# Another merge order for the stages of four batches, with the PSUM banks given out along it

## What was changed

`MERGE` is replaced by another list, of 852 entries instead of 882, and `PLACES` by another string of bank numbers along the new order. The stages of each batch, their own order within the batch, the batches of each slot, and the instructions of every stage stay as they are. The lists are cut here to their ends:

```diff
 MERGE = (
-    (1, 2), (0, 2), (3, 2), (0, 1), (1, 1), (3, 2), (1, 1), (0, 1), (3, 1), (2, 2), (1, 1), (3, 1), (1, 1), (2, 1), (0, 2), (2, 2),
-    (1, 2), (0, 1), (1, 2), (3, 4), (1, 1), (3, 1), (1, 1), (0, 1), (3, 1), (1, 1), (3, 2), (2, 1), (0, 3), (1, 3), (2, 1), (1, 4),
...
-    (2, 2), (1, 1), (0, 2), (2, 1), (1, 1), (3, 1), (2, 2), (1, 1), (3, 3), (1, 1), (2, 2), (1, 1), (2, 1), (1, 2), (2, 2), (0, 1),
-    (2, 1), (1, 3),
+    (1, 2), (3, 2), (2, 2), (1, 1), (0, 2), (2, 1), (3, 1), (0, 1), (2, 1), (0, 1), (1, 1), (3, 1), (2, 2), (3, 2), (1, 2), (0, 1),
+    (3, 2), (1, 1), (3, 2), (0, 1), (3, 4), (1, 2), (3, 1), (0, 1), (3, 3), (0, 2), (1, 2), (0, 1), (1, 1), (3, 2), (0, 1), (1, 1),
...
+    (2, 2), (3, 1), (1, 1), (3, 1), (2, 1), (3, 1), (1, 2), (2, 1), (3, 2), (1, 1), (0, 1), (2, 1), (3, 1), (2, 1), (1, 1), (2, 1),
+    (1, 1), (2, 1), (1, 3), (2, 3),
 )
...
 PLACES = (
-    "012001023104230423402640261020264520640460142604260262650265026024620020642452064064602605650242062141214501246016042670"
...
-    "42104621460204260412364246012036412345323232320123232323232"
+    "010213012304104204621640162102612460264010462146164206420642306241624264620467202460204240762304601604201220463406342542"
...
+    "41236206240672306246240162045126401230130101021023232323232"
 )
```

More of the change, by code:

```diff
@@ L164 @@
 PLACES = (
-    "012001023104230423402640261020264520640460142604260262650265026024620020642452064064602605650242062141214501246016042670"
-    "470042764601245260246702401202302460246304624014252045401240320132023232320101214620261012467206450264014620642012064120"
-    "146264262642641024064064360460462462043064034632012064204646216234624602460523046364026301245206452604120640210241064062"
-    "401672306120462046023012320102610106210120123202064520640265625062056204012401401260426426410460640624024540260260262064"
-    "102462106241262462045604064014601230120264562450124602640324632012062306401621402034602306126403101240123042320124010101"
-    "012323204620406523402046046024670264020426204601246042602642462416024606064126412461643062452604234206523402024601021026"
-    "42104621460204260412364246012036412345323232320123232323232"
+    "010213012304104204621640162102612460264010462146164206420642306241624264620467202460204240762304601604201220463406342542"
+    "605401406420670240625401624067230620643042670426012320126012320301401201010232301246207246207624762046702670241241624610"
+    "642045624260260462046201460250026462042067206204026406216414620164204504260452640632062102640123014630164301606240623462"
+    "604320124602134505015402520454502454501230426012031232063042402324603403460264026412364126420450264206402674072401420420"
+    "246017640742040246024612360234502645620456576026450120462046024760164201230142601236042301230231012304676767012640461042"
+    "106720624764206426045260264420642016404620404261246162046247204026602467204024601014261264102406346304620454206754062406"
+    "41236206240672306246240162045126401230130101021023232323232"
 )
```

## What the kernel has to compute

```python
def block0(x, c, context):
    shift_a, scale_a, gate_a, shift_m, scale_m, gate_m = split(silu(c) @ W_mod + b_mod, 6)
    q, k, v = heads(modulate(ln(x), shift_a, scale_a) @ W_qkv + b_qkv)
    x = x + gate_a * (softmax(q @ k.T * scale) @ v @ W_proj + b_proj)
    qc, (kc, vc) = heads(ln(x) @ W_qc + b_qc), heads(ln(context) @ W_kvc + b_kvc)
    x = x + softmax(qc @ kc.T * scale) @ vc @ W_cproj + b_cproj
    h = gelu(modulate(ln(x), shift_m, scale_m) @ W_mlp1 + b_mlp1)
    return x + gate_m * (h @ W_mlp2 + b_mlp2)

def block1(x, emb, context):
    q, k, v = heads(adaln(x, emb, 1) @ qkv_w.T)
    x = x + softmax(rope(q) @ rope(k).T * scale) @ v @ sa_out_w.T
    qc, kc, vc = heads(adaln(x, emb, 2) @ q_w.T), heads(context @ k_w.T), heads(context @ v_w.T)
    x = x + softmax(rope(qc) @ rope(kc).T * scale) @ vc @ ca_out_w.T
    return x + gelu(adaln(x, emb, 3) @ ffn_w1.T + ffn_b1) @ ffn_w2.T + ffn_b2
```

## The kernel as it stood

| what | before |
|---|---|
| median of 3 runs | 914.96 us (913.72 to 915.49) |
| profiled execution, its own time | 915.22 us |
| span of the profiled execution | 913.2 us |
| mean granted TensorE clock | 0.989 |
| TensorE matmul busy | 878.9 us (96%) |
| TensorE weight load busy | 635.9 us (70%) |
| VectorE busy | 594.2 us (65%) |
| ScalarE busy | 408.3 us (45%) |
| GpSimd busy | 174.4 us (19%) |

### Its profile

How to read it: one execution, slowest core, us unless ns; L and a number is a source line. 1 busy time by engine, 2 the same in 40 slices (tenths; PEclk the granted TensorE clock), 3 DMA queues, 4 the chain that set the end, 5 groups by cost and what they waited for, 6 DMA issues and landing times.

```text
span 913.2 us, 17874 instructions
## 1 busy us (share of the span) xinstructions
PE 878.9 (96%) x7273; PEld 635.9 (70%) x7273; DVE 594.2 (65%) x1170; ACT 408.3 (45%) x689; POOL 174.4 (19%) x440
## 2 busy tenths in 40 slices
PE   3999999999999999999999999999999999999998
PEld 2765567678876667667787656677688755666887
DVE  4476764775577597784743596773874686899610
ACT  1314651664223545645435535545624346456521
POOL 5000111122212102121120111222322110132210
PEclk9999997999999999999999999999999999999999
DMA  9520003000000000000000000000000000000000
GB/s 318 206 94 2 2 1 100 5 5 24 24 24 24 2 2 1 6 4 24 9 24 24 13 1 6 1 11 1 2 1 1 1 1 1 2 1 3 1 24 23
DMA packets 17240, 23.22 MB, mean 25 GB/s; under 512 B 4115, under 2 KB 13312, under 8 KB 17160
## 3 DMA queue, kind: packets, MB, share of 16 engines
q1 hardware_dynamic: 15624, 21.67, 7.0%
q10 hardware_dynamic: 1536, 0.41, 0.2%
HBM read 19.95 MB, written 2.13 MB: 24 GB/s over the span
## 4 chain that ended last, share of the span: by engine, by line
PE 87%; DVE 7%; ACT 2%; issue 1%; DMA 1%; POOL 1%; ACTq 0%; DVEq 0%; POOLq 0%
PE psum L996 21%; PE psum L1155 12%; PE psum L1094 9%; PE psum L1134 9%; PE psum L1065 8%; PE psum L1144 7%; PE psum L1105 4%; PE psum L1005 3%; PE psum L1071 2%; PE psum L988 2%; PE psum L1099 2%; ACT probs L672 2%; PE psum L1029 2%; PE psum L1037 1%; DVE nmax L832 1%
## 5 line engine op out<-in xcount | busy, mean ns | idle before, releaser
L672 ACT ACTIVATE probs<-psum 128x1024 f32<-128x1024 f32 (+1 forms) x192 | 188.0, 1021 | 165.0 <-PE psum L1099 119.9
L832 DVE TENSOR_REDUCE nmax<-psum 128x4 f32<-128x1024 f32 (+1 forms) x192 | 200.4, 1075 | 54.8 <-PE psum L1065 39.0
L1094 PE MATMUL psum<-q,hT 32*128 32x256 f32 x1024 | 121.4, 399 | 1.4 <-DVE nmax L832 1.1
L996 PE MATMUL psum<-xT,w_up 128*128 128x256 f32 x512 | 117.7, 382 | 0.4 <-ACT xT L619 0.4
L1155 PE MATMUL psum<-w_down,hT 128*128 128x256 f32 x512 | 113.6, 380 | 0.0
L996 PEld LDWEIGHTS psum<-xT,w_up 128*128 128x128 f32 x512 | 95.3, 190 | 17.7 <-issue 5.7
L1155 PEld LDWEIGHTS psum<-w_down,hT 128*128 128x128 f32 x512 | 96.6, 190 | 15.3 <-issue 1.7
L1065 PE MATMUL psum<-hT,q 32*128 32x512 f32 x512 | 101.5, 632 | 0.5 <-ACT probs L672 0.2
L1094 PEld LDWEIGHTS psum<-q,hT 32*128 32x128 f32 x1024 | 82.5, 186 | 27.3 <-issue 15.3
L689 ACT ACTIVATE hT<-psum,b_up 128x256 f32<-128x256 f32 x128 | 53.7, 471 | 81.9 <-PE psum L996 81.7
L576 POOL CAST nparts<-nmax 128x8 bf16<-128x8 f32 x128 | 22.3, 210 | 303.6 <-DVE nmax L832 303.5
(11 more groups left out here) (114 smaller groups left out, 1198.0 us busy)
## 6 DMA issues: line engine op xcount, KB each, us to landing
gates<-gates_dram SPq DMA_DIRECT2D x8, 512.0 KB, 3.8
x<-in_x SPq DMA_DIRECT2D x8, 256.0 KB, 4.5
w_up<-in_w_up SPq DMA_DIRECT2D x2, 1024.0 KB, 7.8
w_down<-in_w_down SPq DMA_DIRECT2D x2, 1024.0 KB, 10.3
out<-x SPq DMA_DIRECT2D x8, 256.0 KB, 2.2
w_qkv<-in_w_qkv SPq DMA_DIRECT2D x2, 768.0 KB, 8.3
probs<-in_w_mod SPq DMA_DIRECT2D x1, 1024.0 KB
w_kvc<-in_w_kvc SPq DMA_DIRECT2D x2, 512.0 KB, 10.8
```

Source lines behind the costliest of these rows:

```text
L672: reads(a.activation(probs[0:rows, buf, at:at + 2, :], two(full(act, key))[0:rows], ACT.Exp, scale=SCALE), key)
L832: reads(d.tensor_reduce(to, src, AX.X, ALU.max, negate=True), key)
L996: last = t_.matmul(ps[:, m * N:(m + 1) * N], w[:, kk, at + m * P:at + (m + 1) * P], xT[s][:, kk, :], start=(kk == 0), stop=(kk == KT - 1))
L1094: t_.matmul(ps[:, i, t * N:(t + 1) * N], k[s][quarter(j), m, h, t * P:(t + 1) * P], q[s][quarter(j), m, :], start=(t == 0), stop=False, ti ...
```

## Forecast, written ahead of the run

The prediction took TensorE, busy for 96% of the span, to bound the kernel. From 914.96 us it took off 2 us for waits and 4.5 us for new complementary pairs, giving about 908.5 us, range 895 to 921 us.

## Measured

The kernel now needs 6.4% less time.

The kernel after takes 856.27 us, the median of four runs (854.73 to 857.03), where the kernel before takes 914.75 us, also the median of four; the ratio is 0.9359 with a 95% interval of 0.9342 to 0.9376. The profiled execution took 856.78 us, its span is 854.8 us and its mean granted clock 0.996.

The account below looks back on a forecast made before the run.

Parts of the forecast that it names:

- stages that run side by side: Score and weight stages on TensorE: complementary neighbours use the other 32-row quarters; new pairs were to save 4.5 us.
- waits: TensorE's listed waits behind the first, about 14 us: most were expected to stay, with perhaps 2 us saved.
- the clock: TensorE stretches partly at 1.2 GHz, worth 8.5 us: expected to move with the order, counted as nothing, widening the range.
- the number of new side-by-side pairs: Score and weight stages: with 30 merge entries fewer, about 8 joins were guessed to give a new complementary pair.
- The price of a pair: Each extra pair of complementary neighbours among TensorE's score and weight stages was to save about 0.57 us.
- Start and end: Four loads and layer norms first, two down-projections last: expected to hardly change.
- The case that the prediction set against itself: New merge breaks ten complementary pairs at 0.57 us and meets one more slow-clock stretch of 3.4 us, ending near 924 us.

## Afterwards

### Why the prediction was right in direction and wrong in size

The forecast was 908.5 us, 6.5 us saved; the kernel after takes 856.27 us, and 58.5 us are saved. The prediction took 4.5 us for stages that run side by side, 2 us for waits and nothing for the clock. In the traces these came to 24.5 us, to 12.5 us of idle time with probably 10.6 us of hidden waits, and to 6.8 us. The step that failed worst is the number of new side-by-side pairs, guessed at 8 where the order holds 35; the next is that most waits were taken to stay.

**The main cause.** Score and weight stages multiply q and k on two of the four 32-row quarters of TensorE's array. The new order puts more of them next to neighbours on the other two quarters, so that two stages run at once. Direct neighbours on opposite quarters rose from 204 to 239, and those on the same quarters fell from 28 to 12. Worked out from the starts of such stages in the traces this is 24.5 us of the 58.4 us by which the span shrank, the largest single part; shorter waits, below, are nearly as much. With the order and the banks kept, and only the score stages of three slots in four put on other quarters, so that the same sum came back to 266.2 us (265.8 before the change, 241.3 after), the kernel took 881.97 us, 25.7 us more; 23.2 us of them lay in these stages. With all four slots changed it took 892.55 us, 36.3 us more; 33.9 us of them lay in these stages, where the same sum gave 35.6 us. These edits parted mostly pairs of two score stages, while 31 of the 35 new pairs are a score and a weight stage; for those the sum rests on the starts in the traces, where one such pair took 1.29 us side by side and 2.13 us on the same quarters.

Two neighbouring score stages took 1.07 us on four quarters and 1.92 us on two. This agrees with the Trainium skill, "TensorEngine Tiling (Array Packing)", Key Properties, which says that different tiles can load weights and multiply in parallel.

**The number of pairs was guessed where it could be counted.** The prediction read eight new pairs off the shorter list of merge entries. The order is fixed in the program, and walking along it gives 35 more opposite neighbours, 16 of them in place of neighbours on the same quarters.

**The price of a pair was too low.** The prediction named the right mechanism, and took 0.57 us a pair: it read eight score records in 1.14 us as eight matmuls, four stages. But an f32 matmul leaves two records here: 128 self-attention score stages of two matmuls each give 256 matmuls, and the page counts 512. The eight records are two stages, and the four records in 1.13 us are one stage. So two score stages on opposite quarters cost about as much as one alone, and such a pair saves about 1.04 us (2 x 1.057 - 1.071). Two weight stages save 0.73 us (2 x 1.281 - 1.829). Over all kinds, the sum gives 0.77 us for an opposite neighbour (155.7 us for 204 before, 183.5 us for 239 after) and 0.2 us for one on the same quarters. The number was the larger miss: 35 pairs at 0.57 us would have made 20 us, 8 pairs at 0.77 us only 6 us.

**The waits were taken as fixed.** The prediction expected most waits to stay and 2 us to be saved; it put the listed waits behind the first at about 14 us, where the list adds up to 16.6. TensorE's idle time between stages fell from 15.9 to 3.4 us, and another 10.6 us went from the score and weight stages beyond what their quarters explain. The idle time stands in the profile. That the 10.6 us are waits that the modelled ends of matmuls cover is supported by the new order with its banks given by a simple rule (the one used longest ago): the same stages on the same quarters then had 20.1 us of such time instead of 10.0, and the kernel took 874.29 us. There one score stage started 1.49 us behind its partner, right after a reduction on VectorE, and the profile shows 0.37 us of that as idle. That all of the 10.6 us are such waits is not shown. Under this one rule the old order idled 25.5 us and the new one 8.0, so most of the idle time goes with the order. Of the 16.6 us of waits that were listed before, behind the first, 12.0 us were for results: normalised input and context, exponentials ahead of the products with v, normalised attention. That the new order leaves more work between a result and its use is the likely reason; it was argued, not tried.

**The clock was counted as nothing.** The prediction saw 8.5 us of loss at 1.2 GHz and expected neither gain nor loss from it. Such stretches cost 10.2 us in the trace before and 3.4 us in the one after. In the executions beside the experiments the kernel before ran from 908.16 us at a mean clock of 0.996 to 918.99 us at 0.985; at the clock of the kernel after it would thus still take about 908 us, and some 51 us of the gain have nothing to do with the clock.

**The banks alone do not make the gain, but they keep it.** With the simple rule for the banks in both orders, the two orders took 937.44 and 874.29 us, 63.2 us apart. With the rule in place of its own string of banks the new order is 18.0 us slower, so without that string only about 40 us of the 58.5 would be left.

**What held.** Start and end did not move: 18.9 and 19.6 us up to the first stage's matmul, 3.3 and 3.4 us behind the last. The case that the prediction set against itself, ten broken pairs and a further slow stretch, did not occur; it would have ended at 924 us, outside the stated range of 895 to 921 us. All other stages took 4.8 us less; this part was not looked into.

### What to carry to other kernels

A TensorE that is 96% busy can still spend nearly a third of its time (286 of 913 us here) on stages that each use half of its rows; for those, count along the program order how often neighbours sit on different rows, because that overlap shows neither as idle time nor as a wait. Before taking a price from a merged timeline line, check how many records one instruction leaves. When an order changes, overlap, waits and clock all change at once, and only a run that keeps the order and changes the rows tells the first from the others.

### What the runs showed of the hardware that was not expected

By their recorded starts, matmuls on different quarters do not keep the program's order among themselves: where two weight stages on opposite quarters are neighbours, the f32 matmuls of the second started 0.548 us after those of the first, while the bf16 matmuls of the first, earlier in the program, started 0.967 us after its first matmul (the trace before). A partner that starts 0.548 us late makes two weight stages side by side take 1.83 us; behind a score stage it starts 0.013 us late, and two score stages take only 1.07 us. The Trainium skill, "TensorE: Matmul & The Clock Gate", says under "Step-by-step: what each phase is for" that the matmuls themselves stay in program order; for matmuls on different quarters the recorded starts here differ from that, and the measurement decides.

In all six traces the clock fell to 1.2 GHz while TensorE, shown as busy, worked on the 24 f32 matmuls (48 records) that make the second block's modulation. That these matmuls caused it was not tried. Of the kernel before:

```profile
138.94 3.63 PE L1162 MATMUL psum<-silu,w_up 128*128 128x8 f32 x32
142.44 2.87 PE L1162 MATMUL psum<-silu,w_down 128*128 128x8 f32 x16
```

Its clock was halved from 143.2 us for 10.24 us; in the kernel after such records begin at 125.58 us, and the clock was halved from 130.7 us for 6.83 us. The third slow stretch of the kernel before, from 590.3 us, came just after a wait for the exponentials:

```profile
589.66 1.32 PE L1134 MATMUL psum<-probs,vc 77*32 77x256 f32 x16 [1.45 <-ACT probs L672]
```

The kernel after has no such wait and no slow stretch there. That the wait caused it was not tried.
